# Two of chunk 2's eight shared-FFN tiles run ahead of the experts in layer 0 as well

### What is the reference?

```python
x = x + 0.5 * ffn(layernorm(x))
x = x + attention(layernorm(x))
x = x + 0.5 * ffn(layernorm(x))

def ffn(x):                                    # x (1024 tokens as reference shape, 2048 here)
    xn = x * rsqrt(mean(x * x) + eps)
    probs = softmax(xn @ router_w.T)           # 8 experts
    top-2 of probs, renormalised to weights w
    dispatch[e] = the first `capacity` tokens that chose expert e
    eout[e] = (silu(x[dispatch[e]] @ rg[e]) * (x[dispatch[e]] @ ru[e])) @ rd[e]   # hidden 512
    routed  = scatter-add of eout[e] * w to the tokens' rows
    shared  = (silu(x @ sg) * (x @ su)) @ sd                                      # hidden 1024
    return shared + routed

def attention(x):                              # 16 heads of 8 columns
    q, k, v = x @ Wq.T, x @ Wk.T, x @ Wv.T     # split into heads
    z = softmax over k of (sum over the tokens of q * k / sqrt(8))    # 8 x 8 per head
    return merge(z applied to v) @ Wo.T
```

### What does the change do?

In layer 0 too, chunk 2's shared FFN is now cut in two units: two of its tiles run before the experts (slots 16 and 17, experts in 18 to 49) and six after them (50 to 55), chunk 3 stays in 56 to 63. Layer 1 keeps its four. The four tables are written anew for this order. Among their moves: VectorE's `start` (conversion of constants) comes behind the first chunk's statistics and no longer ahead of them; GpSimd's first `split` comes ahead of `ffn_pow 1`; `warm` goes from 6 matmuls at half-slot 127 to 11 at half-slot 112; `a_turn 0` stays at half-slot 115, `combine 0` goes from 107 to 109, `a_apply 0` from 113 to 112.

```diff
 TENSOR_STAGES = (
-    (115, "a_turn", 0), (115, "a_gram", 0), (117, "a_gq", 0), (118, "a_kq", 0), (119, "a_gram", 1),
...
-    (127, "a_kq", 2), (127, "transpose", 4), (127, "warm", 6), (128, "route", 4), (129, "a_pv", 2), (130, "rank", 4),
...
+    (112, "warm", 11), (115, "a_turn", 0), (115, "a_gram", 0), (116, "a_gq", 0), (117, "a_kq", 0), (119, "a_gram", 1),
...
 SCALAR_STAGES = (
...
+    (33, "split", 18), (45, "split", 19), (112, "a_apply", 0), (113, "a_gram", 0), (113, "a_turn", 0),
...
 VECTOR_STAGES = (
-    (-103, "start", 0), (-27, "ln", 0), (-25, "ln_var", 0), (-21, "ln", 1), (-19, "ln_var", 1), (-16, "apply", 0),
...
-    (107, "combine", 0), (108, "a_stats", 0), (109, "a_var", 0), (111, "combine", 1), (112, "a_stats", 1),
...
+    (-94, "ln", 0), (-48, "ln_var", 0), (-40, "start", 0), (-33, "ln", 1), (-31, "ln_var", 1), (-26, "apply", 0),
...
+    (30, "split", 16), (33, "split", 18), (54, "split", 19), (109, "combine", 0), (109, "a_stats", 0),
+    (110, "a_var", 0), (111, "combine", 1), (111, "a_stats", 1), (111, "a_var", 1), (114, "combine", 2),
...
 POOL_STAGES = (
-    ("ffn_pow", 0), ("ffn_pow", 1), ("split", 0), ("ffn_pow", 2), ("ffn_rms", 0), ("split", 1), ("ffn_rms", 1),
...
+    ("ffn_pow", 0), ("split", 0), ("ffn_pow", 1), ("ffn_pow", 2), ("ffn_rms", 0), ("split", 1), ("ffn_rms", 1),
...
-    EARLY_TILES = 4
+    EARLY_TILES = (2, 4)
...
-    cut = [(SHARED, (2, 0, EARLY_TILES)), (SHARED, (2, EARLY_TILES, HT_SHARED - EARLY_TILES))]
-    order = [shared[:2] + experts + shared[2:], shared[:2] + cut[:1] + experts + cut[1:] + shared[3:]]
+    order = []
+    for early in EARLY_TILES:
+        cut = [(SHARED, (2, 0, early)), (SHARED, (2, early, HT_SHARED - early))]
+        order.append(shared[:2] + cut[:1] + experts + cut[1:] + shared[3:])
```

More of the change, by code:

```diff
@@ L23 @@
 TENSOR_STAGES = (
-    (-52, "transpose", 0), (-13, "route", 0), (-11, "transpose", 1), (1, "rank", 0), (3, "route", 1),
-    (3, "transpose", 2), (8, "rank", 1), (9, "slot_map", 0), (10, "route", 2), (13, "transpose", 3), (13, "rank", 2),
-    (14, "slot_map", 1), (15, "route", 3), (20, "rank", 3), (21, "slot_map", 2), (24, "slot_map", 3),
-    (115, "a_turn", 0), (115, "a_gram", 0), (117, "a_gq", 0), (118, "a_kq", 0), (119, "a_gram", 1),
-    (119, "a_turn", 1), (120, "a_gq", 1), (121, "a_kq", 1), (124, "a_pv", 0), (125, "a_turn", 2), (125, "a_mix", 0),
@@ L29 @@
-    (126, "a_out", 0), (126, "a_gram", 2), (126, "a_pv", 1), (126, "a_gq", 2), (126, "a_mix", 1), (127, "a_out", 1),
-    (127, "a_kq", 2), (127, "transpose", 4), (127, "warm", 6), (128, "route", 4), (129, "a_pv", 2), (130, "rank", 4),
-    (131, "transpose", 5), (133, "a_mix", 2), (134, "a_out", 2), (135, "route", 5), (136, "a_gram", 3),
-    (136, "a_turn", 3), (137, "a_gq", 3), (137, "rank", 5), (138, "a_kq", 3), (139, "transpose", 6),
-    (139, "slot_map", 4), (141, "route", 6), (142, "a_pv", 3), (143, "a_mix", 3), (144, "a_out", 3), (145, "rank", 6),
@@ L34 @@
-    (149, "slot_map", 5), (150, "transpose", 7), (152, "route", 7), (155, "rank", 7), (156, "slot_map", 6),
-    (159, "slot_map", 7),
+    (-62, "transpose", 0), (-28, "route", 0), (-11, "transpose", 1), (0, "rank", 0), (3, "transpose", 2),
+    (3, "route", 1), (8, "rank", 1), (8, "transpose", 3), (8, "slot_map", 0), (9, "route", 2), (13, "rank", 2),
+    (14, "slot_map", 1), (17, "route", 3), (21, "rank", 3), (22, "slot_map", 2), (29, "slot_map", 3),
+    (112, "warm", 11), (115, "a_turn", 0), (115, "a_gram", 0), (116, "a_gq", 0), (117, "a_kq", 0), (119, "a_gram", 1),
@@ new lines @@
+    (120, "a_turn", 1), (121, "a_gq", 1), (123, "a_kq", 1), (123, "a_pv", 0), (124, "a_mix", 0), (124, "a_turn", 2),
+    (125, "a_out", 0), (126, "a_gram", 2), (126, "a_pv", 1), (126, "a_mix", 1), (126, "a_gq", 2), (126, "a_out", 1),
+    (127, "transpose", 4), (127, "a_kq", 2), (128, "route", 4), (130, "a_pv", 2), (131, "transpose", 5),
+    (132, "rank", 4), (133, "a_mix", 2), (134, "a_out", 2), (135, "route", 5), (136, "a_gram", 3), (136, "rank", 5),
+    (136, "a_turn", 3), (137, "a_gq", 3), (138, "a_kq", 3), (139, "slot_map", 4), (139, "transpose", 6),
@@ L36 @@
+    (141, "route", 6), (141, "a_pv", 3), (142, "a_mix", 3), (144, "a_out", 3), (145, "rank", 6), (147, "slot_map", 5),
+    (151, "transpose", 7), (153, "route", 7), (155, "rank", 7), (156, "slot_map", 6), (159, "slot_map", 7),
 )
 SCALAR_STAGES = (
-    (-132, "split", 0), (-124, "transpose", 0), (-33, "split", 1), (-22, "apply", 1), (-15, "split", 2),
-    (-13, "transpose", 1), (-11, "split", 3), (-7, "apply", 2), (1, "split", 4), (4, "split", 5), (6, "transpose", 2),
-    (7, "split", 6), (8, "gate", 0), (9, "gate", 1), (11, "split", 7), (12, "apply", 3), (13, "transpose", 3),
@@ L41 @@
[L41 to L50, removed]
+    (-156, "split", 0), (-112, "transpose", 0), (-74, "split", 1), (-43, "apply", 1), (-33, "split", 2),
@@ new lines @@
+    (-26, "apply", 2), (-14, "transpose", 1), (-3, "split", 3), (0, "split", 4), (0, "gate", 0), (1, "transpose", 2),
+    (5, "split", 5), (5, "split", 6), (5, "apply", 3), (9, "gate", 1), (10, "transpose", 3), (13, "gate", 2),
+    (14, "split", 7), (15, "split", 8), (20, "split", 9), (20, "split", 10), (22, "split", 11), (24, "split", 12),
+    (24, "split", 13), (25, "gate", 3), (26, "split", 14), (28, "split", 15), (29, "split", 16), (33, "split", 17),
+    (33, "split", 18), (45, "split", 19), (112, "a_apply", 0), (113, "a_gram", 0), (113, "a_turn", 0),
@@ new lines @@
+    (115, "a_gq", 0), (118, "a_apply", 1), (120, "a_gram", 1), (120, "a_exp", 0), (120, "a_turn", 1),
+    (122, "a_gq", 1), (123, "a_apply", 2), (123, "a_pv", 0), (124, "a_exp", 1), (124, "a_mix", 0), (124, "a_turn", 2),
+    (125, "a_gram", 2), (126, "a_pv", 1), (127, "a_mix", 1), (127, "a_gq", 2), (128, "apply", 4),
+    (128, "transpose", 4), (128, "a_exp", 2), (130, "apply", 5), (131, "a_pv", 2), (132, "gate", 4),
+    (132, "transpose", 5), (133, "a_mix", 2), (135, "a_apply", 3), (138, "a_gram", 3), (138, "a_turn", 3),
@@ L51 @@
+    (138, "a_gq", 3), (138, "apply", 6), (139, "a_exp", 3), (140, "transpose", 6), (141, "a_pv", 3),
+    (141, "a_mix", 3), (148, "apply", 7), (151, "transpose", 7), (153, "gate", 5), (154, "gate", 6), (155, "gate", 7),
 )
 VECTOR_STAGES = (
-    (-103, "start", 0), (-27, "ln", 0), (-25, "ln_var", 0), (-21, "ln", 1), (-19, "ln_var", 1), (-16, "apply", 0),
-    (-11, "ln", 2), (-11, "transpose", 0), (-11, "ln_var", 2), (-11, "ln", 3), (-10, "rms", 0), (-5, "rms", 1),
-    (-5, "rms", 2), (-4, "ln_var", 3), (-3, "best", 0), (-3, "choose", 0), (-2, "transpose", 1), (0, "rank", 0),
@@ L56 @@
[L56 to L60, removed]
@@ L61 @@
-    (107, "combine", 0), (108, "a_stats", 0), (109, "a_var", 0), (111, "combine", 1), (112, "a_stats", 1),
[L62 to L74, removed]
+    (-94, "ln", 0), (-48, "ln_var", 0), (-40, "start", 0), (-33, "ln", 1), (-31, "ln_var", 1), (-26, "apply", 0),
+    (-15, "ln", 2), (-13, "transpose", 0), (-12, "ln_var", 2), (-11, "ln", 3), (-10, "rms", 0), (-8, "rms", 1),
@@ new lines @@
+    (-5, "ln_var", 3), (-3, "rms", 2), (-2, "best", 0), (-2, "choose", 0), (-2, "transpose", 1), (-1, "rank", 0),
+    (2, "place", 0), (4, "transpose", 2), (5, "best", 1), (6, "choose", 1), (7, "rank", 1), (8, "rms", 3),
+    (8, "slot_map", 0), (8, "place", 1), (10, "best", 2), (11, "choose", 2), (13, "rank", 2), (13, "transpose", 3),
+    (14, "slot_map", 1), (15, "place", 2), (15, "split", 8), (17, "best", 3), (18, "split", 9), (18, "choose", 3),
+    (19, "rank", 3), (21, "slot_map", 2), (22, "split", 10), (26, "place", 3), (27, "split", 14), (28, "slot_map", 3),
@@ new lines @@
+    (30, "split", 16), (33, "split", 18), (54, "split", 19), (109, "combine", 0), (109, "a_stats", 0),
+    (110, "a_var", 0), (111, "combine", 1), (111, "a_stats", 1), (111, "a_var", 1), (114, "combine", 2),
+    (116, "a_kq", 0), (118, "a_own", 0), (119, "a_stats", 2), (119, "a_var", 2), (120, "a_exp", 0),
+    (120, "a_norm", 0), (121, "combine", 3), (122, "a_kq", 1), (123, "a_own", 1), (124, "a_exp", 1),
+    (124, "a_norm", 1), (125, "a_out", 0), (125, "ln", 4), (126, "ln_var", 4), (126, "rms", 4), (126, "a_out", 1),
@@ new lines @@
+    (126, "ln", 5), (127, "transpose", 4), (127, "a_kq", 2), (128, "a_own", 2), (128, "ln_var", 5), (128, "a_exp", 2),
+    (129, "a_norm", 2), (129, "best", 4), (130, "rms", 5), (132, "choose", 4), (132, "a_stats", 3), (132, "rank", 4),
+    (132, "transpose", 5), (133, "a_var", 3), (133, "place", 4), (133, "a_out", 2), (133, "best", 5),
+    (133, "choose", 5), (134, "ln", 6), (134, "ln_var", 6), (135, "rms", 6), (137, "rank", 5), (137, "a_kq", 3),
+    (138, "a_own", 3), (139, "slot_map", 4), (139, "a_exp", 3), (140, "transpose", 6), (140, "a_norm", 3),
@@ L75 @@
+    (141, "best", 6), (141, "place", 5), (142, "choose", 6), (143, "a_out", 3), (143, "rank", 6), (145, "ln", 7),
+    (146, "ln_var", 7), (148, "slot_map", 5), (148, "place", 6), (152, "rms", 7), (152, "transpose", 7),
```

(13 more changed lines are left out.)

### Where does the old version spend its time?

One profiled execution on the slowest core, in us unless ns is written; L12 is line 12 of the kernel. 1 busy time (PEld: TensorE's weight loads), 2 busy tenths in 40 slices (PEclk: granted clock), 3 DMA queues, 4 the chain that ended last, 5 costly groups with the idle time before them and its releaser, 6 DMA issues.

```text
span 302.5 us, 5544 instructions
## 1 busy us (share of the span) xinstructions
PE 286.4 (95%) x1862; PEld 252.2 (83%) x1862; DVE 205.8 (68%) x749; ACT 125.6 (42%) x284; POOL 132.9 (44%) x153
## 2 busy tenths in 40 slices
PE   0698999999999999999989999999999999999996
PEld 0587888798888888899877989988898888888886
DVE  4999897586566543794879989887455556644564
ACT  2563643455444433273545374332334344433221
POOL 6792313777877753021012230201762777774000
PEclk9999999999999999999999999999999999999999
DMA  7569925385111100620000002101220111110481
GB/s 210 199 184 338 357 61 170 90 287 184 31 47 44 46 35 24 204 75 3 0 0 2 1 2 71 39 1 38 44 44 11 44 44 47 44 46 36 139 245 35
DMA packets 25935, 26.62 MB, mean 88 GB/s; under 512 B 2866, under 2 KB 19380, under 8 KB 25780
## 3 DMA queue, kind: packets, MB, share of 16 engines
q1 hardware_dynamic: 18052, 18.49, 19.1%
q0 software_dynamic: 3072, 5.31, 6.4%
q10 hardware_dynamic: 4784, 2.48, 2.8%
HBM read 16.25 MB, written 10.01 MB: 87 GB/s over the span
## 4 chain that ended last, share of the span: by engine, by line
PE 85%; DVE 9%; DMA 2%; issue 1%; POOL 1%; ACT 0%; ACTq 0%; DVEq 0%
PE psD L516 16%; PE psD L523 11%; PE psG L441 8%; PE psU L441 7%; PE psU L443 7%; PE psG L442 7%; PE psU L442 7%; PE psG L443 7%; PE psM L592 2%; PE psM L599 2%; PE psM L554 1%; PE psM L617 1%; PE psM L657 1%; DVE stat L839 1%; DMA wr<-w_router 1%
## 5 line engine op out<-in xcount | busy, mean ns | idle before, releaser
L713 ACT ACTIVATE S<-psG 128x512 f32<-128x512 f32 (+1 forms) x127 | 65.7, 517 | 126.5 <-PE psU L443 124.4
L828 DVE TENSOR_TENSOR Hd<-S,psU 128x512 f32<-128x512 f32 (+1 forms) x127 | 73.9, 582 | 51.2 <-ACT S L713 48.4
L516 PE MATMUL psD<-wd,Hd 128*128 128x128 f32 x480 | 64.6, 276 | 0.0
L516 PEld LDWEIGHTS psD<-wd,Hd 128*128 128x128 f32 x480 | 61.7, 191 | 3.5
L1173 POOL DMA_INDIRECT xg<-rows,slot_row x48 | 45.9, 956 | 29.2 <-DVE slot_row L976 15.3
L1187 POOL DMA_INDIRECT sums<-yw,home x48 | 45.9, 956 | 26.8 <-DVE yw L1017 15.2
L523 PE MATMUL psD<-Hd,wd 128*128 128x320 f32 x128 | 44.6, 432 | 0.0
L1134 POOL TENSOR_TENSOR rstd<-var_eps,mhalf 128x4 f32<-128x4 f32 x11 | 11.1, 1013 | 63.3 <-DVE var_eps L849 63.3
L441 PE MATMUL psG<-xT_hi,wgu_hi 128*128 128x512 f32 (+1 forms) x67 | 32.5, 485 | 1.2 <-DVE Hd L828 1.0
L441 PE MATMUL psG<-xgT_hi,wgu_hi 128*128 128x320 f32 x64 | 29.8, 465 | 0.3 <-DVE xgT_lo L987 0.3
L441 PE MATMUL psU<-xT_hi,wgu_hi 128*128 128x512 f32 (+1 forms) x67 | 26.1, 390 | 0.0
(11 more groups left out here) (158 smaller groups left out, 520.6 us busy)
## 6 DMA issues: line engine op xcount, KB each, us to landing
raw<-w_gate_up SPq DMA_DIRECT2D x20, 256.0 KB, 3.5
sums<-zeros SPq DMA_DIRECT2D x16, 256.0 KB, 6.9
sums<-sums SPq DMA_DIRECT2D x16, 256.0 KB, 3.2
rows<-XN ACTq DMA_DIRECT2D x8, 262.0 KB, 3.6
wd<-w_down SPq DMA_DIRECT2D x1, 2048.0 KB, 9.5
X<-x SPq DMA_DIRECT2D x3, 256.0 KB, 5.1
xg<-rows,slot_row POOLq DMA_INDIRECT x48, 2.6
sums<-yw,home POOLq DMA_INDIRECT x48, 2.2
```

The source lines that it names most:

```text
L516: mm = pe.matmul((psM[0] if late else psD[u % 2])[:, tokens], Hd[:, n % H_RING, tokens], wd[:, ht * P:(ht + 1) * P], start=(k == 0 and t i ...
L713: act.activation(S[:, n % 2, 0:N], psG[n % 2][:, 0:N], ACT.Silu).then_inc(silu_done, 1)
L828: dve.tensor_tensor(Hd[:, n % H_RING, 0:N], S[:, n % 2, 0:N], psU[n % 2][:, 0:N], ALU.mult)\
```

### How fast was the old version?

| what | before |
|---|---|
| time, median of 3 runs | 304.39 us (304.35 to 304.91) |
| profiled execution | 304.28 us, span 302.5 us |
| TensorE (PE) busy | 286.4 us (95%) |
| VectorE (DVE) busy | 205.8 us (68%) |
| ScalarE (ACT) busy | 125.6 us (42%) |
| GpSimd (POOL) busy | 132.9 us (44%) |
| share of PE in the chain that ended last | 85% |
| granted TensorE clock | full in all 40 slices |

### What did the forecast say?

TensorE was taken as the bound, busy 286.4 of 302.5 us. A 2.8 us loss behind the experts less 1.7 us of gains made 1.1 us slower: 305.4 us forecast, range 302.8 to 307.2 us.

### Did it help?

Slower: a run takes 0.97% more time than it did.

The changed kernel took 307.35 us (median of five, 307.16 to 308.45) against 304.39 us before: 2.96 us slower, a ratio of 1.0097 with a 95% interval of 1.0081 to 1.0113. The forecast was 305.4 us with a range that ended at 307.2 us.

The account below looks back on a forecast made before the run.

Parts of the forecast that it names:

- the step that held: Behind the experts: two slots fewer lie ahead of the first attention transpose, so TensorE comes 4.5 us earlier and must wait.
- the hole: TensorE's wait at the first attention transpose: rows ready after 18.6 us, TensorE there after 15.8 us, so 2.8 us lost.
- a tighter order: Between slot 49 and the normalised rows: the new order saves about 0.9 us of 19.5 us.
- The filling: The 11 warm matmuls at half-slot 112: they fill TensorE's wait behind the experts and win nothing.
- The step that failed: Gains at the experts' entry, at the kernel's start and in smaller waits: 1.7 us together.
- smaller waits: Waits of TensorE, at no named place, that the new order closes: 0.3 us won.
- The entry: Experts' entry: two more slots cover TensorE's waits of 0.4 us (first gather) and 0.3 us (low part); at most 0.7 us won.
- The start: First normalised rows: TensorE's 9.3 us wait may shorten, as the constants' conversion now follows the first statistics; 0.7 us won.
- the six warm matmuls: Taken out at half-slot 127: they stood in a wait for the transposed rows, which stays, so they win nothing.

### Why was the prediction wrong?

**The main cause, and the step that held.** The prediction said that a tile put ahead of the experts is taken from the work behind them, under which the experts' rows are scattered, summed and normalised for the attention, and sized the hole at 2.8 us. This is what happened: 2.40 of the 2.96 us were lost between slots 56 and 57 (127.76 and 132.45 us after, 127.95 and 130.24 us before). That the lost cover is the cause was shown by changing the number of early tiles with the tables kept and no warm matmuls: TensorE's wait ahead of slot 57 was 0 with one tile, 1.07 us with two, 3.35 us with three; from two to three it grew by 2.28 us, one slot. The hole opened one slot earlier than the prediction placed it, which had it at the attention's transpose: VectorE makes a product that slot 57 needs behind the sums. With the first sums moved behind that product slot 57 was free, but TensorE then stood 2.40 us at the transpose, and the time was 308.37 us. So it is the chain's length and not the place of one piece.

**The size of the hole.** The prediction counted 19.5 us from slot 49 to the normalised rows, took 0.9 us off for a tighter order without a row for it, and let TensorE arrive after 15.8 us. (Slot 49 is the second behind the experts' last gate and up, not the first as it says; slot 48 began at 109.81 us. The sum doesn't depend on that.) The rewritten tables shortened the chain by more than 0.9 us: from the same place it took 18.05 us in the changed kernel, whose load of the sums took 4.39 us, and 17.13 us without the warm matmuls, where it took 3.46 us. That leaves 2.2 and 1.3 us of wait, and 1.33 us is the step that the kernel without warm matmuls shows.

**The filling was not free.** The prediction said that the 11 warm matmuls fill the hole "and win nothing". They hold TensorE for 2.55 us whatever the wait beneath them. In the changed kernel's profile the product that slot 57 needs came 0.21 us before slot 57 began, so filling and wait were about equal. With the order of gathers in layer 1 put back and the filling kept, it came 0.94 us before, and the step was 2.40 us all the same. Without the filling the kernel took 306.66 us in place of 307.35, and the step was 1.33 us. The forecast size was near (2.8 against 2.40 us) partly by luck: the chain was shorter than forecast, and a slow load and the filling made up for it.

**The step that failed: 1.7 us to be won.** The prediction set against the hole 0.7 us at the experts' entry, 0.7 us at the start and 0.3 us of smaller waits. Up to slot 56 the kernel had won 0.19 us in all.

- *The entry.* Two more slots were to cover the routing, but the new tables spent them: the last part of the slot map moved from 49.56 to 55.32 us, the first gather from 51.68 to 56.50 us and the first expert's transposes from 57.31 to 61.76 us. The wait of 0.4 us for the gather left this place, one of 0.3 us stayed, and nothing was left of it at slot 56. TensorE's table has this last part at half-slot 24 before and 29 after; the prediction didn't set these five half-slots against the two slots.
- *The start.* The constants' conversion no longer stands ahead of the first statistics, and these began 0.96 us earlier, but the first slot only 0.15 us. VectorE normalises chunk 0 behind the statistics of chunk 1. In the changed kernel these waited 0.21 us for the load of chunk 1's rows, and the normalising began 1.47 us behind their start. So that load is now what the start waits for, and the conversion is no longer. In seven profiles with this order VectorE waited 0.21 to 1.27 us for it, and TensorE's wait at the start was 9.1 to 10.1 us, against 9.3 us in the one of the kernel before: even the 0.15 us can't be told from this spread.

**The step that was missing: GpSimd's list.** One gather had changed places with one scatter in layer 1, and the prediction didn't speak of it. GpSimd issues without a longer pause than 0.3 us in that stretch, so the last expert's gather began at 260.44 us in place of 254.40, and slot 111 fell back by 0.59 us. With the two put back that step was gone in both kernels where it was tried. In the times it doesn't show beyond doubt (307.05 against 307.35 us with the list put back alone).

**The sum.** 2.40 + 0.59 − 0.19 = 2.80 us, with 0.1 us gathered between the steps: 2.9 us, and 2.96 measured. Forecast were 2.8 − 1.7 = 1.1 us (which makes 305.5 us, not the 305.4 us stated). The direction and the mechanism held; the gains were mis-sized by 1.5 us and one loss of 0.6 us was overlooked, which put the time 0.15 us beyond the range.

The prediction also held that the six warm matmuls taken out at the end of layer 0 give nothing back, and this was right: 1.46 us of them and a wait of 0.26 us became a wait of 1.1 us, with more of other pieces in between, and slot 64 came 2.11 us late after slot 57's 2.21.

**What stays open.** Why the load of chunk 1's rows lands up to 1 us later in one profile than in another, why the load of the sums took 4.39 us in the changed kernel and 3.43 to 3.66 us in five other profiles, and why the wait for the first gathered rows is 0 to 1.1 us with two early tiles, isn't known. Because of these spreads the parts are known from the traces, and their sum isn't shown in the times: the kernel without warm matmuls and with the list put back took 307.33 us. The new tables with no early tile in layer 0, and the old ones with two, were not run.

### What carries over to other kernels?

Work moved ahead of a stage is cover taken from behind it: on a queue that is full, size both handovers, by the length of the chain that each has to hide, before counting a gain. Slack given to a stage is a gain only if the pieces of that stage keep their old times; read every moved line of a schedule, the list of the DMA-issuing engine too. Filler on the bounding engine makes it look busy in a hole: take it out once, to see how long the wait beneath it is. And where a chain hangs on a load, one profile gives one of its lengths.

### What did the runs show of the hardware?

With three early tiles a wait of TensorE of 3.35 us cost more than itself: behind it the granted clock read 0.72 from 136 to 140 us, and matmuls of 512 columns started 0.43 us apart in place of 0.23, until it read 1.00 again from 140 us. Waits of 1.07 us and 2.40 us in the profiles of two other runs left it at 1.00, and the matmuls behind them 0.23 us apart. 512 columns in 0.43 us are 1.2 GHz. The Trainium skill ("TensorE: Matmul & The Clock Gate", section "Part 1: The HAM clock gate") names 1.2 and 2.4 GHz as the clock's two rates; the pitch here agrees with the lower one. The fall isn't the same in every execution: the mean granted clock was 0.989 to 0.994 in three of the four with three early tiles and 1.000 in the fourth, and 0.994 in some executions of the runs whose profiles show waits of 2.22 and 2.40 us. Whether warm matmuls in the long hole would have kept the clock up was not run.

The granted clock doesn't show everything: in the changed kernel it reads 1.00 from 13.6 to 16.3 us, where matmuls of 256 columns start 0.21 us apart, which is 1.2 GHz by the pitch; from 16.8 us on they start 0.12 us apart. Only the pitch shows the slower rate at the start.

A load of the sums, issued behind the last scatter, took between 3.43 us (128.00 to 131.43 us, with three early tiles) and 4.39 us (124.25 to 128.64 us, in the changed kernel) until VectorE, which stood waiting, could add it: 1 us that no schedule with fixed places can count on.
